# A decoder layer on eight cores: biases carried in row 0 of centred weights, one transposition of the maxima per tile, k halves shared between two engines

## The chip, the cores and the metric

The kernel runs on all eight cores of one Trainium2 chip. Each core takes an eighth of the batches and all the weights; the cores exchange nothing. The metric is device microseconds of the slowest core for one execution. A core has five instruction queues: PE (TensorE, matmuls), DVE (VectorE), ACT (ScalarE), POOL (GpSimd) and SP (SyncE, which here issues nearly all DMAs). Each runs its queue in order, and semaphores order them against each other.

## The reference, cut to what matters

`x` is [64, 64, 128]: per core 8 batches of 64 tokens, 512 tokens. One layer, everything float32:

```python
x = x + attn(layernorm(x)) # 16 heads of depth 8, rope over the heads, softmax, @ w_fc + b_fc
x = x + gate(layernorm(x)) # q * r, r = decayed running sum of ctx*ctx over the tokens (decay 0.9)
x = x + ffn(layernorm(x))  # below
# attn: qkv = x @ w_qkv + b_qkv;  out = softmax(q k^T / sqrt(8)) v;  out @ w_fc + b_fc
# ffn:  h = relu(x @ W1 + b1);  sel = argmax(softmax(h @ W2 + b2));
#       out = x @ expert_W[sel] + expert_b[sel]   (8 experts, one chosen per token)
```

`layernorm` has no scale and no shift: every row it makes sums to zero.

## The kernel before, in words

A core's 512 tokens are four tiles t = 0..3 of 128 tokens. `X`, `C` (ctx), `x1`, `x2` and `O` hold 128 tokens x 128 features a tile. For each tile:

- LN1: statistics on DVE (`spread(1)` L454, `mean(1)` L460), `widen1` L308 and `root1` L315 on POOL, the normalised tile `xn1` on DVE (tile 0, L465) or POOL (L321).
- PE turns `xn1` (`xT_turn` L886), then `project` makes q and k (L898), each followed by a second matmul of `one_row` with `b_sb` that adds the bias (L899), and v (L911). q and k are split into fp16 high and low halves (`hi` on ACT L712, `lo` on DVE L476), turned (L922), and copied to `qkT` (ACT L722, L726; DVE L482 for tile 0's k).
- Scores are computed twice: as ps_s (L929) for the row maxima (`maximum`, DVE L487), and transposed as ps_e (L969) for the exponentials. The maxima are turned, one transposition for each of two halves of the heads (`mT_turn` L978), copied by ACT with two copies (L733) and subtracted inside ps_e (L988). Then exp (ACT L739), `weigh` with V (L1007), division (DVE L495, L500), `attT` (L1015, L745).
- `project_out`: the product with w_fc (L1021), a matmul that adds X (L1022) and one that adds the output bias (L1023). v's bias is folded into that output bias. LN2's statistics read the result in PSUM and ACT copies it to `x1` (L751).
- LN2: `widen2` and `root2` on POOL, `gate` L508 and `add2` L514 on DVE. LN3 likewise gives `xn3` (L519).
- The experts: all eight are computed for every token (L1077) on top of a matmul that writes their biases (`expert_bias` L1066), and a one-hot mask (L526 to L543) chooses among them: `product` (L550, tiles 0 and 1) or `select` (L561, tiles 2 and 3) on DVE for the first four, ACT (L770) for the last four, folds on POOL (L328 to L346) or sums on PE (L1085).

The biases of w_fc, W2 and the experts enter in bf16: POOL splits each one into three bf16 parts (`out_top` to `expert_spread`, L189 to L279) and a matmul of ones with them adds them in.

The weights come in whole transfers of 128 partitions, one matrix row each, all in SP's queue (L195 to L218) but for `ident` in ACT's (L684). The small ones have other shapes: `b_sb`, `b_fc_sb` and `b2_sb` 3 rows each, `lower_sb` 24 rows, `shift_sb` and the three parts of `eb_sb` 8 rows each, `b1_sb` and `w2_sb` 64 rows. The order of every engine's work is written out by hand, one call a line, at the end of each engine's function. PE's list also holds `warm` and `idle`: matmuls on zeros (L862) that keep PE busy where it would wait.

## Time and profile before

| | |
|---|---|
| median of 3 runs | 53.51 us (53.45 to 53.63) |
| the profiled execution | 53.62 us |
| its span, first to last instruction of the slowest core | 51.8 us |
| PE, DVE, ACT, POOL busy | 45.6, 32.2, 25.0, 26.5 us |
| moved by DMA on this core | 1.88 MB, mean 36 GB/s |
| expert weights (512 KB), issue to landing | 5.5 us |

The profile is of one execution. The span leaves out 53.62 - 51.8 = 1.8 us around it. PE's busy time holds the matmuls on zeros, and the ends of matmuls are modelled, so a busy PE is not one at its limit. The chain of waits follows the last instruction back to what released it, step by step.

### The profile page before, as it was taken

Reading aid. Unit: us, or ns where it says so; the run is one execution under the profiler, and the core shown is the slowest. Engines: PE = TensorE matmul, PEld = TensorE weight load, DVE = VectorE, ACT = ScalarE, POOL = GpSimd, SP = SyncE. Lnnn points to the kernel's source line nnn. Section 1 sums busy time; section 2 is a strip of 40 time slices with the busy share of each in tenths; the row PEclk is TensorE's granted clock in tenths of the full one; section 3 lists DMA queues with packets and bytes.
Section 4 is the critical chain, followed back from the end, with each engine's and each line's share of the span. In section 5 each row is a group of like instructions: output and inputs, shape, how many; then the busy total and the mean of one; then the engine's idle time right before and its main releaser. Section 6 shows DMA issues by size and latency. Waiting matters only on the chain.

```text
span 51.8 us, 1809 instructions; the slowest of 8 cores (51.6 to 51.8 us)
## 1 busy us (share of the span) xinstructions
PE 45.6 (88%) x666; PEld 35.5 (69%) x666; DVE 32.2 (62%) x105; ACT 25.0 (48%) x76; POOL 26.5 (51%) x60
## 2 busy tenths in 40 slices
...
DMA packets 4014, 1.88 MB, mean 36 GB/s; under 512 B 768, under 2 KB 4006, under 8 KB 4006
## 3 DMA queue, kind: packets, MB, share of 16 engines
q1 hardware_dynamic: 3862, 1.71, 14.5%
...
q10 hardware_dynamic: 144, 0.07, 0.4%
...
HBM read 1.51 MB, written 0.26 MB: 34 GB/s over the span
## 4 chain that ended last, share of the span: by engine, by line
PE 38%; DVE 20%; POOL 14%; issue 7%; DMA 7%; SPq 4%; ACT 4%; DVEq 1%; POOLq 0%
DMA X<-in_x_dram 7%; PE ps_c L1007 6%; POOL rstd L315 5%; POOL xn L321 4%; DVE x L514 3%; DVE mine L561 3%; PE ps_k L1077 3%; PE ps_e L988 3%; DVE mx L487 2%; PE ps_s L911 2%; PE ps_c L1085 2%; PE ps_d L873 2%; PE ps_s L929 2%; POOL kv L301 2%; PE ps_e L969 2%
## 5 line engine op out<-in xcount | busy, mean ns | idle before, releaser
L308 POOL TENSOR_TENSOR ve<-mv,eps_sb 128x1 f32<-128x1 f32 x12 | 2.3, 191 | 19.0 <-DVE mv L460 19.0
L862 PE MATMUL ps_d<-still 128*128 128x256 f16 x42 | 8.0, 345 | 1.2 <-DVE still L409 1.0
L315 POOL TENSOR_TENSOR rstd<-ve,half 128x1 f32<-128x1 f32 x12 | 6.8, 563 | 0.8 <-POOL ve L308 0.2
L862 PEld LDWEIGHTS ps_d<-still 128*128 128x128 f16 x42 | 5.0, 125 | 3.0 <-DVE still L409 1.0
L487 DVE TENSOR_REDUCE mx<-ps_s 128x8 f32<-128x512 f32 x8 | 5.1, 685 | 1.9 <-PE ps_s L929 1.9
L1007 PEld LDWEIGHTS ps_c<-V,ET 128*64 128x64 f32 x128 | 4.1, 137 | 1.1 <-issue 0.8
L739 ACT ACTIVATE ET<-ps_e 128x512 f32<-128x512 f32 x8 | 4.7, 612 | 0.2 <-PE ps_e L988 0.2
L1007 PE MATMUL ps_c<-V,ET 128*64 128x18 f32 x128 | 4.6, 213 | 0.0
L1077 PE MATMUL ps_s<-ew_sb,x3T 128*128 128x256 f32 x16 | 4.4, 388 | 0.0
L770 ACT ACTIVATE mine<-ps_s,mask 128x128 f32<-128x128 f32 x8 | 2.3, 370 | 3.4 <-DVE mask L543 3.4
L745 ACT COPY attT<-ps_c 128x128 f32<-128x128 f32 x4 | 1.1, 268 | 5.1 <-PE ps_c L1015 5.1
L929 PE MATMUL ps_s<-qkT 32*64 32x64 f16 x128 | 3.5, 195 | 0.0
L969 PE MATMUL ps_e<-qkT 32*64 32x64 f16 x128 | 3.3, 192 | 0.0
L476 DVE TENSOR_TENSOR parts<-ps_k,parts 128x256 f16<-128x256 f32 x4 | 1.7, 424 | 2.6 <-ACT parts L712 2.5
L770 ACT ACTIVATE mine<-ps_k,mask 128x128 f32<-128x128 f32 x8 | 2.8, 377 | 1.0 <-DVE mask L543 1.0
L514 DVE SCALAR_TENSOR_TENSOR x<-gated,rstd,x 128x128 f32<-128x128 f32 x4 | 2.3, 584 | 1.5 <-POOL rstd L315 1.5
L703 ACT COPY xT<-ps_q 128x128 f32<-128x128 f32 x4 | 1.1, 280 | 4.1 <-PE ps_q L886 4.1
L733 ACT ACTIVATE mT<-ps_s 8x128 f16<-8x128 f32 x8 | 1.9, 262 | 2.1 <-PE ps_s L978 2.0
L1077 PEld LDWEIGHTS ps_s<-ew_sb,x3T 128*128 128x128 f32 x16 | 2.7, 191 | 0.2
L969 PEld LDWEIGHTS ps_e<-qkT 32*64 32x64 f16 x128 | 2.8, 107 | 0.0
L495 DVE RECIPROCAL rec<-ps_c 128x16 f32<-128x16 f32 x4 | 1.0, 255 | 2.7 <-PE ps_c L1007 2.6
L929 PEld LDWEIGHTS ps_s<-qkT 32*64 32x64 f16 x128 | 2.4, 105 | 0.4 <-issue 0.2
(141 smaller groups left out, 119.9 us busy)
## 6 DMA issues: line engine op xcount, KB each, us to landing
ew_sb<-in_L_ffn_expert_W_dram SPq DMA_DIRECT2D x1, 512.0 KB, 5.5
...
```

Source lines behind the costliest of these rows:

```text
L308: g.tensor_tensor(ve[:, n - 1, t, :], mv[:, n - 1, t, 1:2], eps_sb[:, :], ALU.add).then_inc(S[f"ve{n}"], 1)
L315: g.tensor_tensor(rstd[:, n - 1, t, :], ve[:, n - 1, t, :], half[:, :], ALU.pow).then_inc(S[f"rstd{n}"], 1)
L321: g.tensor_scalar(xn1[:, t, :], X[:, t, :], mv[:, 0, t, 0:1], rstd[:, 0, t, :], ALU.subtract, ALU.mult).then_inc(S["xn1_pool"], 1)
L487: v.tensor_reduce(mx[:, t, jj, :], ps_s[jj][:, :].rearrange("p (h s) -> p h s", s=T), AX_X, ALU.max).then_inc(S[f"mx{jj}"], 1)
L514: v.scalar_tensor_tensor(out=x2[:, t, :], in0=gated[:, t, :], scalar=rstd[:, 1, t, :], in1=x1[:, t, :], op0=ALU.mult, op1=ALU.add).then_in ...
L739: sc.activation(ET[:, t, jj, :, :].rearrange("p g t -> p (g t)"), ps_e[jj][:, :], ACT.Exp, scale=SCALE).then_inc(S[f"exp{jj}"], 1)
L770: sc.activation(mine[:, t, e, :], ps_y[t][1][:, P * i:P * i + P], ACT.Copy, scale=mask[:, t, e:e + 1]).then_inc(S["late"], 1)
L862: mm(ps[:, 0:WARM_COLS], still[:, 0:P], still[:, :], start=True, stop=True)
L929: return mm(ps[tok, at:at + T], qkT[rows, t, 0, g, tok], qkT[rows, t, 1, g, tok], stop=False, skip_group_check=True, **how)
L969: last = mm(ps_e[jj][T * h2:T * h2 + T, at:at + T], qkT[rows, t, 1, g, tok], qkT[rows, t, 0, g, tok], start=(g == 0 and b == 0), stop=Fals ...
L1007: last = mm(ps_c[tok, VCOL * pair:VCOL * pair + VCOL], ET[:, t, jj, g, tok], V[:, t, b, VCOL * pair:VCOL * pair + VCOL], start=True, stop= ...
L1077: mm(ps_y[t][half][:, two], x3T[:, t, :], ew_sb[:, 2 * n:2 * n + 2, :].rearrange("p e n -> p (e n)"), start=False, stop=True, skip_group_c ...
```

## The change

**Biases in row 0.** A normalised row sums to zero, so its first element is minus the sum of the others, and the row times W is the sum over k >= 1 of xn[k] (W[k] - W[0]). The first element is thus free. `xn1` and `xn3` get a constant 1 there (two memsets on POOL, and the normalisations write columns 1 to 127 only), and each weight matrix becomes W[k] - W[0] in rows 1 to 127 with its bias in row 0. So the bias matmuls of q, k (L899), of the experts (L1066) and of the logits are gone, with POOL's splitting into parts; v's bias is added to v itself. For W2 a spare hidden column of `w1_sb` is set to pass the constant on, and b2 stands in row 64 of `w2_sb`.

**How the centred weights are made.** `w_raw`, `w1_raw` and `ew_raw` get rows 1 to 127 of the matrix by one transfer on 127 partitions and the bias by another into partition 0. `w_row`, `w1_row` and `ew_row` get row 0 of the matrix on partitions 1 to 127 by a broadcast transfer, and zeros on partition 0. Then one subtraction: `center_qk` on DVE, `center_v` (two), `center_1` and `center_e` (four, each of two experts) on POOL.

**The output bias.** `with_bias` on POOL adds b_fc to X into `Xb`, four times; `add1` on DVE adds it to the product in PSUM and writes `x1`. The two extra matmuls of `project_out` and ACT's `x1` copy are gone.

**The maxima.** One transposition for both halves into 16 partitions and one copy by ACT, for each tile. `shift_sb` has a copy for each half; each subtraction reads all 16.

**Others.** DVE copies tile 1's k too. All four tiles use `select`, POOL sums the other four experts and adds the two halves for tiles 0 to 2. All orders are new.

```diff
-FOLDED = [0, 1]
-CHAINED = [2, 3]
-PAIRED = [2]
-K_DVE = [0]
-K_ACT = [1, 2, 3]
+OUT_POOL = [0, 1, 2]
+OUT_DVE = [3]
+PAIRED = [0, 1, 2]
+K_DVE = [0, 1]
+K_ACT = [2, 3]
...
         @block.sync
         def _(sp):
+            w_rest, e_rows = w_qkv[1:P, :], ew.rearrange("e k n -> k e n")
             sp.dma_start(X[:, 0, :], x_t[0]).then_inc(x_in[0], 16)
-            sp.dma_start(w_sb[:, 0:2 * P], w_qkv[:, 0:2 * P]).then_inc(w_in, 16)
-            sp.wait_ge(S["pad_b"], 1)
-            sp.dma_start(b_sb[0:BPARTS, :], row(b_qkv[0:2 * P]).to_broadcast([BPARTS, 2 * P])).then_inc(b_in, 16)
+            sp.dma_start(w_raw[1:P, 0:2 * P], w_rest[:, 0:2 * P]).then_inc(w_in, 16)
+            sp.dma_start(w_raw[0:1, 0:2 * P], row(b_qkv[0:2 * P])).then_inc(w_in, 16)
             sp.dma_start(X[:, 1, :], x_t[1]).then_inc(x_in[1], 16)
-            sp.dma_start(lower_sb[:, :], lower).then_inc(lower_in, 16)
-            sp.dma_start(w_sb[:, 2 * P:], w_qkv[:, 2 * P:]).then_inc(wv_in, 16)
+            sp.dma_start(w_raw[1:P, 2 * P:], w_rest[:, 2 * P:]).then_inc(wv_in, 16)
+            sp.dma_start(w_raw[0:1, 2 * P:], row(b_qkv[2 * P:])).then_inc(wv_in, 16)
+            sp.dma_start(w_row[1:P, 2 * P:], w_qkv[0:1, 2 * P:].to_broadcast([P - 1, P])).then_inc(wv_in, 16)
             sp.dma_start(X[:, 2, :], x_t[2]).then_inc(x_in[2], 16)
+            sp.dma_start(X[:, 3, :], x_t[3]).then_inc(x_in[3], 16)
             sp.wait_ge(S["pad_shift"], 1)
-            sp.dma_start(shift_sb[0:2 * QUADS, :, :], shift).then_inc(shift_in, 16)
-            sp.dma_start(X[:, 3, :], x_t[3]).then_inc(x_in[3], 16)
+            for jj in range(HALVES):
+                sp.dma_start(shift_sb[2 * QUADS * jj:2 * QUADS * jj + 2 * QUADS, jj, :, :], shift).then_inc(shift_in, 16)
             sp.dma_start(C[:, :, :], ctx_all).then_inc(c_in, 16)
             sp.dma_start(late_sb[:, :], late_consts).then_inc(late_in, 16)
             sp.dma_start(wfc[:, :], w_fc).then_inc(fc_in, 16)
-            sp.dma_start(bv_sb[:, :], column(b_qkv[2 * P:3 * P])).then_inc(fc_in, 16)
-            sp.dma_start(b_fc_sb[:, :], row(b_fc).to_broadcast([BPARTS, P])).then_inc(fc_in, 16)
-            for c in range(BPARTS):
-                sp.dma_start(eb_sb[EXPERTS * c:EXPERTS * c + EXPERTS, :], eb).then_inc(eb_in, 16)
-            sp.wait_ge(S["pad_ffn"], 3)
-            sp.dma_start(w1_sb[:, 0:HIDDEN], w1).then_inc(ffn_in, 16)
-            sp.dma_start(b1_sb[0:HIDDEN, :], column(b1)).then_inc(ffn_in, 16)
+            sp.dma_start(b_fc_all[:, :], row(b_fc).to_broadcast([P, P])).then_inc(fc_in, 16)
+            sp.dma_start(w1_raw[1:P, :], w1[1:P, :]).then_inc(ffn_in, 16)
+            sp.dma_start(w1_raw[0:1, :], row(b1)).then_inc(ffn_in, 16)
+            sp.dma_start(w1_row[1:P, :], w1[0:1, :].to_broadcast([P - 1, HIDDEN])).then_inc(ffn_in, 16)
+            sp.wait_ge(S["pad_ffn"], 2)
             sp.dma_start(w2_sb[0:HIDDEN, :], w2).then_inc(ffn_in, 16)
-            sp.dma_start(b2_sb[:, :], row(b2).to_broadcast([BPARTS, EXPERTS])).then_inc(ffn_in, 16)
-            sp.dma_start(ew_sb[:, :, :], ew.rearrange("e k n -> k e n")).then_inc(ew_in, 16)
+            sp.dma_start(w2_sb[HIDDEN:HIDDEN + 1, :], row(b2)).then_inc(ffn_in, 16)
+            sp.dma_start(ew_raw[1:P, :, :], e_rows[1:P]).then_inc(ew_in, 16)
+            sp.dma_start(ew_raw[0:1, :, :], eb.rearrange("(a e) n -> a e n", a=1)).then_inc(ew_in, 16)
+            sp.dma_start(ew_row[1:P, :, :], e_rows[0:1].to_broadcast([P - 1, EXPERTS, P])).then_inc(ew_in, 16)
             for t in range(tiles):
...
+            def center_v(h2):
+                pool.wait_ge(wv_in, 48)
+                pool.wait_ge(S["row_qkv"], 1)
+                pool.wait_ge(S["pad_wv"], 1)
+                to, raw, first_row = (a.rearrange("p (g h d) -> p h g d", h=2, d=DEPTH)[:, h2]
+                                      for a in (w_v[:, h2, :], w_raw[:, 2 * P:], w_row[:, 2 * P:]))
+                g.tensor_tensor(to, raw, first_row, ALU.subtract).then_inc(S["w_v"], 1)
+
+            def center_1(_):
+                pool.wait_ge(ffn_in, 80)
+                pool.wait_ge(S["row_1"], 1)
+                pool.wait_ge(S["pad_ffn"], 1)
+                g.tensor_tensor(w1_sb[:, 0:HIDDEN], w1_raw[:, :], w1_row[:, :], ALU.subtract).then_inc(S["w_1"], 1)
+
+            def center_e(n):
+                two = slice(2 * n, 2 * n + 2)
+                pool.wait_ge(ew_in, 48)
+                pool.wait_ge(S["row_e"], 1)
+                g.tensor_tensor(ew_sb[:, two, :], ew_raw[:, two, :], ew_row[:, two, :], ALU.subtract).then_inc(S["w_e"], 1)
+
+            def with_bias(t):
+                pool.wait_ge(x_in[t], 16)
+                pool.wait_ge(fc_in, 32)
+                g.tensor_tensor(Xb[:, t, :], X[:, t, :], b_fc_all[:, :], ALU.add).then_inc(S["xb"], 1)
...
+            center_v(0)
             widen1(1)
+            center_v(1)
             root1(1)
             widen1(2)
             norm1(1)
+            widen1(3)
             root1(2)
-            widen1(3)
             norm1(2)
             root1(3)
+            square_ctx(0)
+            with_bias(0)
             norm1(3)
-            square_ctx(0)
-            out_top(0)
-            expert_top(0)
-            out_left(0)
-            expert_left(0)
-            gate_top(0)
-            expert_next(0)
-            out_next(0)
-            expert_rows(0)
-            out_rows(0)
-            expert_spread(0)
-            gate_left(0)
-            gate_next(0)
-            gate_rows(0)
+            with_bias(1)
+            with_bias(2)
+            center_1(0)
+            with_bias(3)
+            center_e(0)
+            center_e(1)
+            center_e(2)
+            center_e(3)
...
+            def center_qk(_):
+                dve.wait_ge(w_in, 48)
+                dve.wait_ge(S["row_qkv"], 1)
+                v.tensor_tensor(w_sb[:, :], w_raw[:, 0:2 * P], w_row[:, 0:2 * P], ALU.subtract).then_inc(S["w_qk"], 1)
...
+            def add1(t):
+                dve.wait_ge(S["fc_ps"], t + 1)
+                dve.wait_ge(S["xb"], t + 1)
+                v.tensor_tensor(x1[:, t, :], ps_c[:, 2 * P:3 * P], Xb[:, t, :], ALU.add).then_inc(S["x1"], 1)
...
             def project_out(t):
                 pe.wait_ge(S["attT"], t + 1)
-                pe.wait_ge(fc_in, 48)
-                pe.wait_ge(S["o_rows"], 1)
-                mm(ps_c[:, 2 * P:3 * P], attT[:, t, :], wfc[:, :], start=True, stop=False)
-                mm(ps_c[:, 2 * P:3 * P], ident, X[:, t, :], start=False, stop=False)
-                mm(ps_c[:, 2 * P:3 * P], ones_rows[:, :], o_rows[:, :], start=False, stop=True).then_inc(S["fc_ps"], 1)
+                pe.wait_ge(fc_in, 32)
+                mm(ps_c[:, 2 * P:3 * P], attT[:, t, :], wfc[:, :], start=True, stop=True).then_inc(S["fc_ps"], 1)
...
-            def expert_bias(half):
-                es = slice(HALF_EXPERTS * half, HALF_EXPERTS * half + HALF_EXPERTS)
-
-                def stage(t):
-                    pe.wait_ge(S["eb_all"], 1)
-                    bank_free(t, half)
-                    mm(ps_y[t][half][:, :], ones_rows[:, :], eb_all[:, es, :].rearrange("p e n -> p (e n)"), start=True,
-                       stop=False, skip_group_check=True)
-                return stage
+                    pe.wait_ge(S["mine"], HALF_EXPERTS * (t - 2) + HALF_EXPERTS)
 
             def experts(n):
                 half, two = n // 2, slice(2 * P * (n % 2), 2 * P * (n % 2) + 2 * P)
 
                 def stage(t):
 
-                    pe.wait_ge(ew_in, 16)
+                    pe.wait_ge(S["w_e"], n + 1)
                     pe.wait_ge(S["x3T"], t + 1)
+                    bank_free(t, half)
                     mm(ps_y[t][half][:, two], x3T[:, t, :], ew_sb[:, 2 * n:2 * n + 2, :].rearrange("p e n -> p (e n)"),
-                       start=False, stop=True, skip_group_check=True).then_inc(S[("ya_ps", "yb_ps")[half]], 1)
+                       start=True, stop=True).then_inc(S[("ya_ps", "yb_ps")[half]], 1)
...```

The rest follows from it: the memsets for the padding, the normalisations' `[:, t, 1:]`, one `mT_turn` and `mT_copy` a tile, and the lists of calls for DVE, ACT and PE, with more `idle` matmuls on zeros in PE's.

SP's queue, the start of the program, before (`w_sb` the attention weights, `lower_sb` and `b_sb` small tables):

```order
L195 DMA X<-in_x_dram 128x128
L196 DMA w_sb<-in_L_attn_w_qkv_dram 128x256
L198 DMA b_sb<-in_L_attn_b_qkv_dram 3x256
L199 DMA X<-in_x_dram 128x128
L200 DMA lower_sb<-in_lower_dram 24x12
L201 DMA w_sb<-in_L_attn_w_qkv_dram 128x128
L202 DMA X<-in_x_dram 128x128
```

and now:

```order
L174 DMA X<-in_x_dram 128x128
L175 DMA w_raw<-in_L_attn_w_qkv_dram 127x256
L176 DMA w_raw<-in_L_attn_b_qkv_dram 1x256
L177 DMA X<-in_x_dram 128x128
L178 DMA w_raw<-in_L_attn_w_qkv_dram 127x128
L179 DMA w_raw<-in_L_attn_b_qkv_dram 1x128
L180 DMA w_row<-in_L_attn_w_qkv_dram 127x128
L181 DMA X<-in_x_dram 128x128
```

Two transfers of 128 partitions became three of 127 here, and `w_row<-` of 127x256 more stands in ACT's queue behind `ident`.

SP's queue, the last loads before the stores, before (both `w_sb` are of the ffn here, W1 and W2):

```order
L214 DMA w_sb<-in_L_ffn_W_dram 128x64
L215 DMA b_sb<-in_L_ffn_b_dram 64x1
L216 DMA w_sb<-in_L_ffn_W_dram 64x8
L217 DMA b_sb<-in_L_ffn_b_dram 3x8
L218 DMA ew_sb<-in_L_ffn_expert_W_dram 128x8x128
```

and now:

```order
L190 DMA w_raw<-in_L_ffn_W_dram 127x64
L191 DMA w_raw<-in_L_ffn_b_dram 1x64
L192 DMA w_row<-in_L_ffn_W_dram 127x64
L194 DMA w_sb<-in_L_ffn_W_dram 64x8
L195 DMA w_sb<-in_L_ffn_b_dram 1x8
L196 DMA ew_raw<-in_L_ffn_expert_W_dram 127x8x128
L197 DMA ew_raw<-in_L_ffn_expert_b_dram 1x1024
L198 DMA ew_row<-in_L_ffn_expert_W_dram 127x8x128
```

The expert weights were one transfer of 128 partitions; now they are two of 127 and one of one partition.

POOL's queue, from the last parts of the biases to tile 0's LN2 (`ve`, `rstd`), before:

```order
L254 TENSOR_TENSOR eb_rows<-eb_rest,eb_above 24x128
L297 TENSOR_TENSOR o_rows<-o_rest,o_above 3x128
L260 TENSOR_TENSOR eb_all<-eb_rows,lower_sb 24x1024
L270 TENSOR_TENSOR b_rest<-b_sb,b_above 3x8
L189 TENSOR_SCALAR b_above<-b_rest,lower_sb 3x8
L279 TENSOR_TENSOR b_rows<-b_rest,b_above 3x8
L308 TENSOR_TENSOR ve<-mv,eps_sb 128x1
L315 TENSOR_TENSOR rstd<-ve,half 128x1
```

and now:

```order
L244 TENSOR_TENSOR Xb<-X,b_fc_all 128x128
L268 TENSOR_SCALAR xn<-X,mv,rstd 128x127
L244 TENSOR_TENSOR Xb<-X,b_fc_all 128x128 x2
L233 TENSOR_TENSOR w_sb<-w_raw,w_row 128x64
L244 TENSOR_TENSOR Xb<-X,b_fc_all 128x128
L239 TENSOR_TENSOR ew_sb<-ew_raw,ew_row 128x256 x4
L255 TENSOR_TENSOR ve<-mv,eps_sb 128x1
```

The four subtractions on the expert weights (`center_e`, L239), which wait for all three expert transfers, stand ahead of the first `widen2` (L255): in POOL's queue LN2 of every tile comes behind them. Before, nothing on POOL waited for the expert weights.

## Rows read from the trace of the kernel before

**Rows 1.** The page: busy time and share of each engine.
```profile
PE 45.6 (88%) x666; PEld 35.5 (69%) x666; DVE 32.2 (62%) x105; ACT 25.0 (48%) x76; POOL 26.5 (51%) x60
```

**Rows 2.** The page: DMA queues, packets, MB, share of 16 engines' span.
```profile
DMA packets 4014, 1.88 MB, mean 36 GB/s; under 512 B 768, under 2 KB 4006, under 8 KB 4006
...
q1 hardware_dynamic: 3862, 1.71, 14.5%
...
q10 hardware_dynamic: 144, 0.07, 0.4%
```

**Rows 3.** DMA answer, 43.5 to 46 us: one tile's store, 128 rows.
```profile
q1 hardware_dynamic: 144, 0.07, 8.7%
```

**Rows 4.** DMA answer, 9.9 to 15.5 us: the expert weights and remains.
```profile
q1 hardware_dynamic: 1180, 0.53, 37.6%
...
ew_sb<-in_L_ffn_expert_W_dram SPq DMA_DIRECT2D x1, 512.0 KB, 5.5
```

**Rows 5.** Windows: PE, PEld, DVE, ACT, POOL busy; PEclk, DMA share, GB/s.
```profile
9.90:15.40 5.50, 4.69 (x97) 3.33 (x95) 2.23 (x5) 2.24 (x8) 5.12 (x10) 1.00 0.39 99
...
12.75:13.00 0.25, 0.25 (x2) 0.09 (x1) 0.00 (x0) 0.00 (x0) 0.25 (x1) 1.00 1.32 393
```

**Rows 6.** Timeline of SP: start us, us, the first load and the last.
```profile
0.73 0.38 SPq L195 DMA_DIRECT2D X<-in_x_dram  x1
...
9.90 0.40 SPq L218 DMA_DIRECT2D ew_sb<-in_L_ffn_expert_W_dram  x1
```

**Rows 7.** Timeline of POOL: end of the bias parts, tile 0's LN2.
```profile
19.18 0.19 POOL L279 TENSOR_TENSOR b_rows<-b_rest,b_above 3x8 bf16<-3x8 f32 x1
20.97 0.19 POOL L308 TENSOR_TENSOR ve<-mv,eps_sb 128x1 f32<-128x1 f32 x1 [1.59 <-DVE mv L460]
21.23 0.63 POOL L315 TENSOR_TENSOR rstd<-ve,half 128x1 f32<-128x1 f32 x1
```

**Rows 8.** Timeline of DVE: mean of LN1, add2 of tile 0, the last instruction.
```profile
4.20 0.18 DVE L460 BATCH_NORM_AGGREGATE mv<-st 128x2 f32<-128x6 f32 x1
...
21.97 0.35 DVE L514 SCALAR_TENSOR_TENSOR x<-gated,rstd,x 128x128 f32<-128x128 f32 x1 [0.52 <-POOL rstd L315]
23.45 1.29 DVE L487 TENSOR_REDUCE mx<-ps_s 128x8 f32<-128x512 f32 x2 [0.59 <-PE ps_s L929]
...
49.58 0.29 DVE L574 TENSOR_TENSOR O<-ps_c,mine 128x128 f32<-128x128 f32 x1 [0.21 <-PE ps_c L1085]
```

**Rows 9.** Groups by form: POOL and DVE operations (busy us, mean ns).
```profile
L337 POOL TENSOR_TENSOR folded<-folded 128x256 f32<-128x256 f32 x2 | 1.5, 727 | 0.1
...
L561 DVE SCALAR_TENSOR_TENSOR mine<-ps_q,mask,mine 128x128 f32<-128x128 f32 x3 | 1.1, 351 | 0.4
...
L550 DVE TENSOR_TENSOR mine<-ps_q,mask 128x512 f32<-128x512 f32 x1 | 0.7, 692 | 0.0
```

**Rows 10.** L862's answer, 1 to 7 us: duration ns min/median/max.
```profile
L862 PE MATMUL ps_d<-still x28: 272/421/421, 1.0 to 6.1; 128*128 128x256 f16 x28
```

**Rows 11.** The chain of waits in order of time: start us, us, what.
```profile
11.21 1.02 POOL kv L301
...
13.39 0.22 PE ps_s L978 x2
...
13.84 0.22 PE ps_k L899 x2
...
19.76 0.22 PE ps_c L1022 x2
19.98 0.06 PE ps_c L1023
...
33.47 0.22 PE ps_s L1066
...
42.66 0.48 DVE xn L519
```

More of the change, by code:

```diff
@@ L141, in decoder_layer @@
         mine = sb("mine", [P, tiles, EXPERTS, P])
-        folded = sb("folded", [P, tiles, HALF_EXPERTS, P])
+        folded = sb("folded", [P, tiles, 3, P])
         O = sb("O", [P, tiles, P])
@@ L185, in keys_ready @@
             return S["kT_act"], K_ACT.index(t) + 1
-        def take(eng, src, above, c, rows):
-            marks = lower_sb[0:rows, 2 * (rows > BPARTS) + c:2 * (rows > BPARTS) + c + 1]
-            return eng.tensor_scalar(above[:, c, :], src, marks, None, ALU.mult)
         block = stack.enter_context(nc.Block())
@@ L584, in _ @@
             clear(0)
-            clear_eb(0)
+            clear_ffn(0)
             v_sums(0)
+            clear_mT(0)
             v_ones(0)
+            clear_ffn(1)
             v_ones(1)
+            clear_ffn(2)
             stats1(0)
+            center_qk(0)
             mean1(0)
@@ L600, in _ @@
             kT_copy(0)
+            max1(0)
+            lo_q(1)
+            lo_k(1)
             max0(0)
-            max1(0)
-            out_bias(0)
-            lo_k(1)
-            lo_q(1)
-            invert(0)
-            divide(0)
+            kT_copy(1)
             max0(1)
@@ L611, in _ @@
             lo_k(2)
+            invert(0)
+            divide(0)
+            add1(0)
             stats2(0)
@@ L614, in _ @@
             gate(0)
+            max1(2)
+            max0(2)
+            invert(1)
             add2(0)
+            divide(1)
             stats3(0)
             mean3(0)
-            max0(2)
-            max1(2)
-            invert(1)
-            norm3(0)
-            divide(1)
             lo_k(3)
             lo_q(3)
+            norm3(0)
+            add1(1)
             stats2(1)
@@ L758, in relu @@
                 act.wait_ge(S["h_ps"], t + 1)
-                act.wait_ge(ffn_in, 64)
-                sc.activation(hT[:, t, :], ps_f[t][:, P:2 * P], ACT.Relu,
-                              bias=b1_sb[:, :]).then_inc(S["hT"], 1)
+                sc.activation(hT[:, t, :], ps_f[t][:, P:2 * P], ACT.Relu).then_inc(S["hT"], 1)
             def late_expert(i):
@@ L873, in decay_sum @@
                 mm(ps_d[:, :], decay, kv[:, :, :].rearrange("p t d -> p (t d)"), start=True, stop=True).then_inc(S["rs_ps"], 1)
-            def bias_v(_):
-                pe.wait_ge(fc_in, 48)
-                mm(ps_c[0:BPARTS, 0:P], bv_sb[:, :].to_broadcast([P, BPARTS]), wfc[:, :], start=True, stop=True).then_inc(S["bv_ps"], 1)
             def xT_turn(t):
@@ L891, in stage @@
                     if t == 0:
[L892 to L894 removed]
+                        pe.wait_ge(S["w_qk"], 1)
                     elif qk:
@@ L897, in stage @@
                     cols = slice(P * qk, P * qk + P)
-                    mm(ps, xT[:, t, :], w_sb[:, cols], start=True, stop=False)
-                    last = mm(ps, one_row[:, :], b_sb[:, cols], start=False, stop=True)
-                    last.then_inc(S[name], 1)
+                    mm(ps, xT[:, t, :], w_sb[:, cols], start=True, stop=True).then_inc(S[name], 1)
                 return stage
```

497 lines of the change are left out of this document (192 added, 305 removed).

## The prediction

> **What bounds the kernel now.** I read the page's busy times first, then the chain of waits in order of time, then the DMA views. PE is busy 88% of the span [rows 1], matmuls on zeros included. The chain hands over between engines with hardly a gap: POOL (kv, at 11.21), PE's stream of bias, score and expert matmuls, DVE's norms [rows 11]. So the kernel is bound by dependent steps on engines that are nearly full, and by no transfer: the last load, the expert weights, is issued at 9.90 [rows 6], lands 5.5 us later [rows 4], at 15.4, and its first reader is an expert matmul after x3T(0), beyond 22 us (x2(0) exists only after 21.97 [rows 8]). That slack of over 10 us is what the change spends.
>
> **How a transfer is spread, from the packet counts.** This decides everything, and the trace can be made to tell it. A transfer of 128 rows of one run makes 144 packets: one tile's store [rows 3] and the load of `ident`, alone in its queue [rows 2]. That is 16 more than its rows, as if each of 16 engines closed its share with one packet. The whole SP queue made 3862 [rows 2]. Its data packets can be counted from the code: X, w_sb (two pieces), late_sb, wfc, bv_sb and w1_sb are ten transfers of 128, b1_sb and w2_sb 64 each, C 512, ew_sb 1024, the stores 512, three small ones of 3 rows, four of 8, one of 24: 1280 + 128 + 512 + 1024 + 512 + 9 + 32 + 24 = 3521. That leaves 341 closing packets. The 18 transfers of 64 or 128 rows take 288 of them, and 53 remain for the eight small ones, not 128. 53 is 3 x 3 + 4 x 8 + 12: a transfer of 3 rows went over 3 engines, one of 8 over 8, one of 24 over 12. Hence a transfer is not always spread over 16. Two readings fit: equal shares, that is the largest number up to 16 that divides the rows (24 gives 12), or shares of rows/16 rounded up (24 in twos, 12 as well). For 127 rows they part altogether: 127 is prime, so equal shares leave one engine with all of it, while rounding up gives 16 engines 8 rows each, the last 7. No 127-row transfer is in this trace, so its price has to be bounded from both sides. I take equal shares, since every share that the counts show is an equal one.
>
> The Trainium skill (DMA: Bandwidth & Descriptors, "Why a DMA increments its semaphore by 16 and not by 1") states the first reading: the largest count up to 16 that divides the slowest dimension of both sides, so that 127 partitions go to one engine; the counts of 3, 8 and 12 above agree with it. It also tells of an exception with shares rounded up, for transfers issued from GpSimd, which these are not.
>
> **The load on that one engine.** The change makes eight transfers on 127 partitions. Bytes per partition: q and k weights 1024, their row 0 again 1024, v 512 + 512, W1 256 + 256, experts 4096 + 4096, together 11776; times 127 this is 1.50 MB. The two expert transfers are 1.04 MB of it, and the last in the queue. Beside it the engine has its sixteenth of the well-spread loads (X, C, late_sb, wfc, b_fc_all, ident: 0.79 MB, so 0.05 MB).
>
> What one engine moves per us of its own busy time: in the store 8.7% x 16 x 2.5 us = 3.48 us for 65.5 KB, 18.8 GB/s [rows 3]; in the stretch of the expert load 37.6% x 16 x 5.6 = 33.7 us for 0.53 MB, 15.7 GB/s [rows 4]; over the whole queue 14.5% x 16 x 51.8 = 120 us for 1.71 MB, 14.2 GB/s [rows 2]; in the densest quarter of a us 393 / 16 = 24.6 GB/s [rows 5]. The lower rates are from stretches in which 16 engines on each of eight cores compete; with one engine a core that is gone, so I take the store's 18.8: 1.55 MB / 18.8 = 82 us. The ends are 63 us (24.6) and 109 us (14.2). By a figure of the Trainium skill (same page, "Where 436 GB/s comes from", 435 GB/s over 16 ports) one engine's ceiling would be 27 GB/s, an estimate of 57 us instead of 82.
>
> The queue of heavy packets begins about 2 us into the span: the first issue is at 0.73 and takes 0.38 [rows 6], the weights are next. So the expert rows are complete at 2 + 82 = 84 us, where 15.4 was before. The rest of the loads come earlier and don't set the end: q and k weights by about 16 us (0.26 MB), v by 23, W1 by 28, and X and C between them, since each engine's share of X(1) is queued behind the 127 rows ahead of it.
>
> **From there to the end.** `center_e` stands ahead of every LN2 on POOL, so that no tile passes LN2 before 84, though its own data wouldn't need the experts. DVE's queue is stopped at add2(0), behind it norm3, divide(1) and all else; PE stops at the turn of att(1), ACT behind it.
> - Four centrings of 128x256: the nearest row is a POOL add of that size, 0.73 [rows 9]. 2.9 us, to 86.9.
> - widen2(0) and root2(0), from 20.97 to 21.86 before [rows 7]: 0.9, to 87.8.
> - From add2(0) to the end of the span before: 51.8 - 21.97 = 29.8 [rows 8]. Of this the maxima of tile 2 (1.29 in the same rows) and their surroundings are already done in the stall, about -2; removed bias matmuls on the path, about -1; `select` for tiles 0 and 1 (4 x 0.35 for 0.69 [rows 9]) +1.4 where DVE is on the path, hidden in part, +0.7; PE starts this stretch after some 50 us without work. Of the matmuls on zeros, with which PE starts the program, most took 421 ns, the quickest of the same shape 272 [rows 10], so I add 1, bounds 0 and 5. Together 28.5, bounds 25 and 33: to 116.3.
> - Around the span 1.8; the profiled execution stands 0.1 over the median: 116.3 + 1.8 - 0.1 = 118.
>
> **The parts of the change that hide.** In PE's stream a bias matmul pair costs 0.22 us on the chain (q, k), the X and output bias 0.28 a tile, an expert bias 0.22 [rows 11]: 8 x 0.22 + 4 x 0.28 + 8 x 0.22 = 4.6 us, of which the chain carries six pairs of q and k, one X and bias and three of the experts, 1.3 + 0.3 + 0.7 = 2.3 (all end before 84, or are counted above). One transposition for each tile fewer, 0.11 each [rows 11]. DVE's k copy of tile 1, the four `with_bias`, the memsets: all ahead of 84, nothing on the path. Cover gone, they would cost what they cost in the rivals.
>
> **Rivals.**
> - *Spread over 16, the change works as drawn; faster.* Rows 127 in shares of 8. Then the start slips: `center_qk` stands ahead of mean1(0) (at 4.20 [rows 8]) and waits for twice the bytes; 0.13 MB more at 99 to 393 GB/s [rows 5] is 0.3 to 1.3, say 1.0, and the subtraction about 0.4: +1.4. PE saves 2.3, and decay_sum(0), which held the first turn of the maxima until kv was there (11.21 + 1.02 [rows 11]), is moved back: -0.8; `select` +0.7: 53.5 - 1.0 = 52.5. For it: 24 rows in 12 shares fit it just as well. Against: it needs an uneven last share, of which no count shows one.
> - *Spread over 16, but the centring is late; slower.* The mechanism is POOL's order. ew_raw is the 21st transfer at 0.44 us a piece ((9.90 - 0.73) / 21 [rows 6]), so issued near 9.5; 0.52 MB more at 99 GB/s [rows 5] moves the landing from 15.4 to about 20, and 2.9 of centring end at 23, where widen2(0) was at 20.97 [rows 7]. With the start's +1.4 and little gained before: 55. It decides from the point where x1(0) is ready before 23.
> - *The forecast's slow case at another rate.* Not a rival but its range: 63 or 109 us for the load with 25 or 33 behind it give 96 and 149.
>
> **Chances.** One engine carries the 127 rows: 84%. Spread and faster: 9%. Spread and late: 7%. Under 0.3% either way (what a measurement of this kernel tells from no change) lie 3 of the last 16. So faster 7%, same 3%, slower 90%. The predicted time is the likeliest case's, 118 us; 96 to 145 leaves out the 16% of the rivals and a few of the slowest rates.
>
> **What would show it.** Right: DMA busy at about a sixteenth from 2 to over 80 us with 15 to 25 GB/s; the last load issued early but landing over 60 us later; POOL's longest wait at the first L239, ended by `ew_row`; the first L255 of LN2 3 us behind it; PE nearly empty from some 40 us on; 28 us from add2(0) to the end. Wrong: an ew_row that lands by 20 us; then POOL's wait at L239 of under 5 us and the length of the first stretch to mean1(0) tell the two rivals apart. A landing at the time forecast with a much shorter end would refute the 28.5, not the mechanism.

## The result, and the profile after

The changed kernel takes 114.29 us (median of 4 executions, 113.81 to 115.76), the one before 53.48 us beside it: 2.133 times as long, 95% interval 2.125 to 2.141. The forecast was 118 us. Ratios here compare executions in which no die fell behind; kernels for which too few were of that kind are given by the median of all their executions, and then the spans by core are read as well.

Engines and queues in the page after, beside [rows 1] and [rows 2]:

```profile
PE 52.3 (47%) x637; PEld 40.7 (36%) x637; DVE 31.0 (28%) x111; ACT 23.0 (20%) x65; POOL 24.4 (22%) x59
...
POOL 6000002049930000000000000000752223264550
PEclk9997555555559999955555555555555555999999
DMA  1100000261100000000000000000000000000011
GB/s 47 29 24 22 22 22 20 65 154 34 20 19 22 28 22 28 22 22 22 22 22 22 22 22 22 22 22 22 3 0 0 12 0 0 3 21 8 0 30 40
...
q1 hardware_dynamic: 4908, 2.38, 7.8%
```

DVE, ACT and POOL do less work than before, and the span has doubled. 22 GB/s stands in nearly every slice up to the 28th, with a DMA share that rounds to nothing. One slice is 2.8 us. Stretches of the same trace (core 3; columns as in [rows 5]):

```profile
40.00:79.00 39.00, 4.18 (x111) 3.47 (x104) 2.48 (x7) 3.07 (x10) 0.00 (x0) 0.60 0.07 22
79.40:83.00 3.60, 0.00 (x0) 0.00 (x0) 0.00 (x0) 0.00 (x0) 3.47 (x6) 0.50 0.00 0
83.00:88.00 5.00, 4.23 (x48) 3.58 (x50) 2.95 (x11) 2.65 (x6) 1.30 (x4) 0.50 0.00 0
88.00:94.00 6.00, 6.00 (x100) 5.37 (x99) 3.42 (x15) 0.88 (x4) 0.93 (x3) 0.50 0.02 5
94.00:112.00 18.00, 15.21 (x118) 12.06 (x116) 11.89 (x46) 7.36 (x25) 8.26 (x17) 0.96 0.05 16
```

For 39 us the DMA share is 0.07, about one engine of sixteen (0.0625), and the four compute engines do next to nothing. Then come 3.6 us of POOL alone, and 11 us in which PE works at a granted clock of 0.50, the lower of its two levels. The waits of that core:

```profile
POOL ew_sb L239 <- DMA ew_row<-in_L_ffn_expert_W_dram: 47.4, 1, 47.4
...
DVE x L451 <- POOL rstd L262: 40.6, 3, 39.3
...
DVE w_sb L363 <- DMA w_raw<-in_L_attn_b_qkv_dram: 15.0, 1, 15.0
```

And POOL's timeline where the second of them ends:

```profile
79.40 2.76 POOL L239 TENSOR_TENSOR ew_sb<-ew_raw,ew_row 128x256 f32<-128x256 f32 x4 [47.40 <-DMA ew_row<-in_L_ffn_expert_W_dram]
82.12 0.19 POOL L255 TENSOR_TENSOR ve<-mv,eps_sb 128x1 f32<-128x1 f32 x1
82.39 0.56 POOL L262 TENSOR_TENSOR rstd<-ve,half 128x1 f32<-128x1 f32 x1
```

So 79.4 us of loading, 2.8 of centring, 0.9 to add2(0) at 83.05, where it stood at 21.97 before [rows 8], and 29.4 from there to the end.

### The profile page after: what moved, and what is told of

It reads as the page before. It is cut to its first block, busy times and chain, and to the rows that moved or that the text cites. A ratio compares the mean times of both kernels' runs of the same rounds, so it can differ in the third digit from the quotient of the medians.

```text
span 112.4 us, 1738 instructions; the slowest of 8 cores (109.7 to 112.4 us)
## 1 busy us (share of the span) xinstructions
PE 52.3 (47%) x637; PEld 40.7 (36%) x637; DVE 31.0 (28%) x111; ACT 23.0 (20%) x65; POOL 24.4 (22%) x59
## 2 busy tenths in 40 slices
POOL 6000002049930000000000000000752223264550
DMA  1100000261100000000000000000000000000011
## 3 DMA queue, kind: packets, MB, share of 16 engines
q1 hardware_dynamic: 4908, 2.38, 7.8%
## 4 chain that ended last, share of the span: by engine, by line
issue 50%; PE 16%; DMA 15%; POOL 10%; DVE 6%; SPq 1%; ACT 0%; DVEq 0%; POOLq 0%
DMA w_raw<-in_L_attn_b_qkv_dram 15%; PE ps_c L912 3%; POOL rstd L262 2%; POOL xn L268 2%; DVE mine L490 2%; POOL ew_sb L239 2%; PE ps_k L970 2%; PE ps_e L894 2%; POOL Xb L244 1%; PE ps_s L970 1%; PE ps_e L876 1%; PE ps_c L925 1%; PE ps_c L978 1%; PE ps_c L920 1%; POOL ve L255 1%
## 5 line engine op out<-in xcount | busy, mean ns | idle before, releaser
L920 PE MATMUL ps_c<-ident,att 128*128 128x128 f32 x4 | 1.6, 389 | 39.2 <-DVE att L437 39.2
L239 POOL TENSOR_TENSOR ew_sb<-ew_raw,ew_row 128x256 f32<-128x256 f32 x4 | 2.8, 722 | 47.4 <-DMA ew_row<-in_L_ffn_expert_W_dram 47.4
L451 DVE SCALAR_TENSOR_TENSOR x<-gated,rstd,x 128x128 f32<-128x128 f32 x4 | 1.3, 328 | 40.6 <-POOL rstd L262 40.6
L776 PE MATMUL ps_d<-still 128*128 128x256 f16 x56 | 11.2, 357 | 1.1 <-DVE still L343 1.0
L255 POOL TENSOR_TENSOR ve<-mv,eps_sb 128x1 f32<-128x1 f32 x12 | 2.6, 216 | 29.4 <-DVE mv L397 29.4
L776 PEld LDWEIGHTS ps_d<-still 128*128 128x128 f16 x56 | 6.6, 125 | 3.5 <-DVE still L343 1.0
L797 PE MATMUL ps_q<-ident,xn 128*128 128x128 f32 x4 | 1.4, 353 | 13.4 <-DVE xn L402 13.4
L262 POOL TENSOR_TENSOR rstd<-ve,half 128x1 f32<-128x1 f32 x12 | 6.8, 564 | 0.7
L363 DVE TENSOR_TENSOR w_sb<-w_raw,w_row 128x256 f32<-128x256 f32 x1 | 0.4, 425 | 15.0 <-DMA w_raw<-in_L_attn_b_qkv_dram 15.0
L836 PE MATMUL ps_s<-qkT 32*64 32x64 f16 x128 | 4.5, 218 | 0.0
L970 PE MATMUL ps_s<-ew_sb,x3T 128*128 128x256 f32 x16 | 4.4, 391 | 0.0
L818 PE MATMUL ps_s<-w_v,xT 128*64 128x128 f32 x32 | 3.2, 326 | 2.7 <-POOL w_v L227 2.5
L876 PE MATMUL ps_e<-qkT 32*64 32x64 f16 x128 | 4.3, 221 | 0.0
L836 PEld LDWEIGHTS ps_s<-qkT 32*64 32x64 f16 x128 | 3.2, 125 | 2.1 <-issue 2.0
```

What stands on the lines that cost most here:

```text
L239: g.tensor_tensor(ew_sb[:, two, :], ew_raw[:, two, :], ew_row[:, two, :], ALU.subtract).then_inc(S["w_e"], 1)
L255: g.tensor_tensor(ve[:, n - 1, t, :], mv[:, n - 1, t, 1:2], eps_sb[:, :], ALU.add).then_inc(S[f"ve{n}"], 1)
L262: g.tensor_tensor(rstd[:, n - 1, t, :], ve[:, n - 1, t, :], half[:, :], ALU.pow).then_inc(S[f"rstd{n}"], 1)
L776: mm(ps[:, 0:WARM_COLS], still[:, 0:P], still[:, :], start=True, stop=True)
L818: last = mm(ps_s[1][T * h2:T * h2 + T, at:at + P], xT[:, t, T * b:T * b + T], w_v[:, h2, :], start=True, stop=True)
L836: return mm(ps[tok, at:at + T], qkT[rows, t, 0, g, tok], qkT[rows, t, 1, g, tok], stop=False, skip_group_check=True, **how)
```

## Experiments

Twelve kernels. "A core" is one of the eight, spans are from its first to its last instruction, and what is said of single cores is read from one profiled execution of each kernel.

### The number of engines that carry a transfer

**e1_split16.** Each transfer of rows 1 to 127 in two, of 112 and 15 partitions:

```diff
+        CUTS = [(1, 113), (113, 128)]
-            sp.dma_start(ew_row[1:P, :, :], e_rows[0:1].to_broadcast([P - 1, EXPERTS, P])).then_inc(ew_in, 16)
+            pieces(sp, lambda a, b: ew_row[a:b, :, :], lambda a, b: e_rows[0:1].to_broadcast([b - a, EXPERTS, P]), ew_in)
```

> The changed kernel, but each transfer of 127 partitions is issued as one of 112 and one of 15 partitions. Equal shares (my theory): 112 goes over 16 engines and 15 over 15, the queue is as it was before the change, the expert rows land near 21 us instead of 79, POOL's centring ends near 24, and the time falls from 114 to 52 to 56 us, my single figure being 54.5. Rival, that the repeated reading of one row (stride 0) is what was slow: the two broadcasts stay slow, the expert rows land beyond 40 us and the time stays over 75 us. Rival, that it is the double load as such: 1.0 MB more through 16 engines would give no more than 10 us, so over 62 us would speak for it.

Measured 58.97 us (58.41 to 60.97), so 55 of the 61 lost us are back with the same bytes. That is 3 us over the upper end of what was expected, and the last group of experiments is about the rest.

**e2_two_engines.** Only the two expert transfers cut, into 122 and 5 partitions.

> The changed kernel, but only the two expert transfers of 127 partitions are cut, into 122 (2 x 61) and 5. Equal shares: 122 rows go over two engines, 61 each, so each of the two takes half of the time (24.9 and 23.9 us before, now about 12.4 each), the expert rows land near 54.5 us instead of 79.3 and the time is 114.3 - 24.8 = 89.5 us. Rival, shares of rows/16 rounded up (122 in eights over 16 engines): landing near 33 us and a time under 72 us. Rival, that the number of rows doesn't matter but only the bytes: 114 us.

Measured 90.88 us, ratio 1.693 (1.681 to 1.704). Its stretch of loading, then POOL's centring (core 3):

```profile
50.00:55.00 5.00, 0.00 (x0) 0.00 (x0) 0.00 (x0) 0.00 (x0) 0.00 (x0) 0.50 0.15 45
```
```profile
55.52 2.76 POOL L245 TENSOR_TENSOR ew_sb<-ew_raw,ew_row 128x256 f32<-128x256 f32 x4 [23.46 <-DMA ew_row<-in_L_ffn_expert_W_dram]
```

45 GB/s instead of 22, the landing 23.9 us earlier (55.5 against 79.4), and the time 23.4 us shorter. If shares were rounded up, 127 rows would have gone over 16 engines already, and a cut into 122 and 5 would have gained nothing. The packets count the engines directly. In ACT's queue after, where 144 are those of `ident` [rows 2], the one transfer of 127 rows adds 128, its rows and a single closing packet:

```profile
q10 hardware_dynamic: 272, 0.20, 0.6%
```

In SP's queue, after, e1 and e2 in this order:

```profile
q1 hardware_dynamic: 4908, 2.38, 7.8%
```
```profile
q1 hardware_dynamic: 5118, 2.38, 17.3%
```
```profile
q1 hardware_dynamic: 4920, 2.38, 9.7%
```

With a closing packet for each engine, 112 + 15 partitions make 16 + 15 of them instead of 1, on the seven transfers of this queue 7 x 30 = 210 more: 4908 + 210 = 5118. 122 + 5 make 2 + 5 instead of 1, 2 x 6 = 12 more: 4920. Both come out to the packet.

**e3_center_late.** The transfers as in the change, `center_e` moved behind tile 1's LN3 in POOL's order.

```diff
-            center_e(0)
...
-            center_e(3)
             widen2(0)
...
             root3(1)
+            center_e(0)
...
+            center_e(3)
             widen2(2)
```

> The changed kernel with all transfers of 127 partitions as they are, but POOL's four subtractions on the expert weights stand behind tile 1's LN3 instead of ahead of tile 0's LN2. The landing stays near 79 us. Theory, that the place of the wait decides what comes behind it: LN2 and LN3 of tiles 0 and 1 go on, the stop moves to PE's first expert matmul, which then starts near 81.5 instead of 91.3 us, and with the same 21 us behind it the time is 104.5 us (102 to 107). Rival, that only the landing counts: 114 us, within 1.5.

Measured 105.04 us, ratio 1.956 (1.945 to 1.968), 9 us less than after. The wait is now PE's own:

```profile
PEld ps_k L970 <- POOL ew_sb L239: 34.7, 1, 34.7
```

POOL's place in the order cost those 9 us; the landing, 79.14 us in this kernel, costs nearly all of the rest.

**e4_split_late.** Both edits together.

> Both: transfers cut into 112 and 15 partitions, and the centring of the expert weights behind tile 1's LN3. If the centring ahead of LN2 costs anything once the transfers are spread, this is 1 to 2 us faster than the kernel with the cut alone: 53 us. If tile 0's attention is ready later than the centring is done anyway, the two are equal within 0.5 us; and if tile 0's experts now wait for the centring, it is slower by up to 1 us.

66.48 us (64.29 to 67.85): a clear miss, by 13 us. Once the rows land early, a late centring stands in PE's way itself:

```profile
PE ps_k L976 <- POOL ew_sb L245: 4.0, 1, 4.0
```

POOL starts it at 38.99, long after the landing. PE waits these 4.0 us in each of the eight cores, and goes on at the lower clock (core 2):

```profile
41.10:45.70 4.60, 4.57 (x19) 3.85 (x20) 2.06 (x10) 1.24 (x3) 1.68 (x3) 0.50 0.00 0
```

Against e1 this kernel loses 7.5 us; the wait is 4 of them, and what the lower clock behind it costs was not measured apart. The two edits do not add: one is a remedy only while the other fault is there.

### PE's clock in the tail

**e8_warm.** The changed kernel with 17 more matmuls on zeros, run while POOL centres:

```diff
             project_q(3)
+            idle(ps_d, "w_e", 1, 17)
             attT_turn(1)
```

> The changed kernel as it is, one transfer of 127 partitions and all, with 17 additional matmuls on zeros in PE's stream ahead of the turn of tile 1's attention, that run while POOL still centres the expert rows. Theory A (after its long idle time PE runs at the lower of its two clocks for 11 us of the tail, and that costs 3 to 5 us): about 110 us. Theory B (the tail is set by VectorE and ScalarE, PE's clock costs 1 us as forecast): 113 to 114 us.

110.56 us, ratio 2.056 (2.040 to 2.073): 3.7 us less than the changed kernel, with more work in it (core 7):

```profile
80.70:86.00 5.30, 4.64 (x39) 3.31 (x40) 1.57 (x6) 0.70 (x2) 3.93 (x8) 0.58 0.00 0
86.00:92.00 6.00, 6.00 (x133) 5.42 (x134) 5.05 (x21) 3.01 (x9) 1.81 (x6) 1.00 0.02 5
...
84.13 0.35 DVE L451 SCALAR_TENSOR_TENSOR x<-gated,rstd,x 128x128 f32<-128x128 f32 x1 [40.43 <-POOL rstd L262]
```

The granted clock is 1.00 where it was 0.50, and 133 matmuls fit into the 6 us that held 100. The expert matmul took 669 ns in the tail after, and 400 ns here:

```profile
L970 PE MATMUL ps_k<-ew_sb,x3T 128*128 128x256 f32 x4 | 2.3, 669 | 0.0
```
```profile
L970 PE MATMUL ps_k<-ew_sb,x3T 128*128 128x256 f32 x4 | 1.3, 400 | 0.0
```

From add2(0) to the end of the span it is 109.1 - 84.13 = 25.0 us instead of 29.4.

### What was left of e1_split16

In e1's slowest core PE stands still for 3.4 us in the middle of a stage, waiting for nothing that the trace shows, and does the next 3.9 us at the lower clock (core 4):

```profile
PE ps_c L918 <- issue: 3.4, 1, 3.4
...
19.70:23.10 3.40, 0.01 (x2) 0.01 (x2) 1.16 (x3) 0.00 (x0) 1.46 (x3) 0.81 0.18 37
23.10:27.00 3.90, 3.90 (x48) 3.50 (x48) 0.55 (x2) 0.95 (x3) 1.32 (x2) 0.50 0.02 4
```

Four of e1's eight cores show such a stop, of 0.5 to 3.4 us; none does before. The theory: PE's next instructions are late. Queue 8 carries 5 packets of 16 KB, marked `instruction`, in each kernel. They go with PE's place in its program and not with the time: the first starts when PE has begun 222 to 232 matmuls and weight loads in the eight cores of the changed kernel, at 28 to 30 us, and 252 to 271 in those of the kernel before, at 11 to 14 us. In e1's four cores with a stop it starts at 333 to 416. A second fault was seen at the start, where DVE waits for q's and k's weights ahead of mean1(0).

**e5_qk_late, e6_mid, e7_mid_gate.** Each is the one before it and one edit:

```diff
-            center_qk(0)
             mean1(0)
             norm1(0)
+            center_qk(0)
```

for e5 on DVE;

```diff
-            center_e(0)
...
             root3(0)
+            center_e(0)
...
             widen2(1)
```

for e6 on POOL, all four of them; and for e7 on SP, ahead of the issue of the row pieces:

```diff
+            sp.wait_ge(S["e_ps0"], 1)
             pieces(sp, lambda a, b: ew_row[a:b, :, :], lambda a, b: e_rows[0:1].to_broadcast([b - a, EXPERTS, P]), ew_in)
```

> The cut of e1_split16 (every row piece moved as 112 + 15 partitions) and, on VectorE, the centring of the q and k weights placed behind the first norm of tile 0 instead of ahead of its mean. Theory A (part of what e1_split16 still loses is the start: its first mean waits 2.5 to 3.0 us for the centring of q and k): the start comes back by 1.5 to 2 us, 57 us, and PE is not idle for 1.9 us before the first turn of x. Theory B (all of the rest is the late instruction fetch of PE behind the expert loads): 59 us, as e1_split16 (58.97). If q and k then are needed before they are centred, the loss only moves: 59 to 60.

> e5_qk_late, and the centring of the expert weights on POOL placed between root3(0) and widen2(1), later than in e1_split16 and earlier than in e4_split_late. Theory A (the rows of the experts land at some 21.6 us and POOL, waiting for them, holds back what stands behind): one to two us less than e5_qk_late, 55 to 56. Theory B (PE's instruction fetch behind the expert loads is the rest): the same as e5_qk_late within 0.5 us.

> e6_mid, and SP issues the loads of the expert rows only when PE has begun tile 0's passes (a wait on SP). Theory A (PE's fetch of instructions stands behind the expert loads in the DMA engines and stalls PE for 0.5 to 3.4 us in the weigh matmuls, and the pause brings its clock down): the fetch comes before the loads again, no pause without a wait, 52 to 54 us and a spread between cores under 1.5 us. Theory B (the fetch is late for another reason): no change against e6_mid, or 1 us more for the later loads.

Measured 56.58 (54.02 to 58.26), 58.8 (57.33 to 59.72) and 61.55 us (59.81 to 62.57). e5 came out as its theory A, and half of its cores end within 50.6 us, where the kernel before has 51.6. e6 went the wrong way and fits neither of its theories: none of its cores stops for more than 0.2 us without a wait, so a late fetch is not what it lost by. In core 5 of both, tile 1's LN2 starts on POOL 1.2 us later in e6, right behind the centring (30.21 against 28.99 us); whether that is all of the 2.2 us was not tested. e7 was expected to be the best and is the worst, and is the most telling. Now every one of the eight cores stops, for 3.2 to 4.7 us, in another stage (core 5):

```profile
PE ps_s L843 <- issue: 4.0, 1, 4.0
...
25.18 0.28 PE L843 MATMUL ps_s<-qkT 32*64 32x64 f16 x12
29.42 0.26 PE L843 MATMUL ps_s<-qkT 32*64 32x64 f16 x2 [3.96 <-issue]
```

The DMA queues of that core, first from 25 to 26.9 us, then from 26.9 to 29 us:

```profile
DMA packets 357, 0.17 MB, mean 91 GB/s; under 512 B 19, under 2 KB 357, under 8 KB 357
q1 hardware_dynamic: 357, 0.17, 46.5%
```
```profile
DMA packets 74, 0.05 MB, mean 23 GB/s; under 512 B 12, under 2 KB 73, under 8 KB 73
q1 hardware_dynamic: 73, 0.03, 6.6%
q8 instruction: 1, 0.02, 2.7%
```

In this core no instruction packet starts until the row pieces are nearly through, at 27.15; PE goes on 2.3 us later. The wait on SP had moved those pieces to 21 to 27 us, on top of a later fetch, and the stop moved with them. Up to that packet PE had begun this much (columns as in [rows 5]):

```profile
0.00:27.15 27.15, 21.43 (x329) 15.73 (x330) 12.22 (x39) 10.94 (x27) 11.23 (x32) 0.87 0.36 85
```

659 matmuls and weight loads: the same 659 stand before the second packet in all eight cores of e7, at 22.4 to 27.2 us, and in the one core of e5 that stops, at 22.5 us. In the cores of the kernels before and after it is 473 to 534. In twelve of the thirteen stops of e1, e5 and e7 PE goes on 2.2 to 2.6 us after the packet has started, in the other 3.4. The stops of e1, and four in e4, all come after 416 of them, where the first packet is the late one. So PE stops at one of two fixed places in its program when the packet that it needs is late. That the row pieces hold the packet back rests on the times, on their moving together in e7 above all, and not on a trace of a single DMA engine: in other cores packets also start while pieces still run (in e1's core 1 at 17.2 us, with pieces until 21.5). So theory A's cause is right as far as the packet goes, and its remedy was wrong: a load put off from one fetch meets the next.

**e9_row_once, e10_row_mid.** e5 and e6 with the expert row copied once to a contiguous 4 KB in memory, and spread from there: 127 pieces of 4 KB for 1016 of 512 bytes.

```diff
+            sp.dma_start(ew_one.rearrange("k (e n) -> k e n", n=P), e_rows[0:1]).then_inc(one_in, 16)
...
+            sp.wait_ge(one_in, 16)
+            pieces(sp, lambda a, b: ew_row[a:b, :, :].rearrange("p e n -> p (e n)"), lambda a, b: ew_one[0:1, :].to_broadcast([b - a, EXPERTS * P]), ew_in)
```

> e5_qk_late, with the expert row laid once in memory as 4 KB in a piece and spread from there over the partitions, so that its 1016 pieces of 512 bytes become 127 of 4 KB. Theory A (the pause of PE without a wait is its third or second fetch of instructions, held behind the long tail of small expert pieces; e7_mid_gate only moved the tail, to 21 to 27 us, and the pause of 4.0 us with it): the tail is gone by 19 us, the pause of 2.2 us of the slow cores goes, 52 to 54 us and all cores within 1.5 us. Theory B (the bytes count, not the pieces, or the fetch is late of itself): as e5_qk_late, 56 to 57 us.

> e9_row_once with the centring of the experts on POOL between root3(0) and widen2(1), as in e6_mid. Theory A (where the rows land early, POOL no longer waits for them in either place, so the place costs only its own 2.8 us): within 1 us of e9_row_once. Theory B (e6_mid was 2.2 us slower than e5_qk_late because the centring stands there in the way of widen2(1)): 1 to 2 us slower than e9_row_once.

56.0 us (52.51 to 56.8) and 56.9 us (55.58 to 58.52). No core of e9 stops for more than 0.3 us without a wait; but in e5 it was one core only, and e6, which keeps the 512-byte pieces, has none either, so this does not show that larger pieces are the remedy. The median moved by 0.6 us, within the spread: in three of its four executions one to four cores still end at 52 to 55 us. In the profile it is now a landing at the start that sets them (core 3, which ends at 53.6):

```profile
POOL w_v L236 <- DMA w_row<-in_L_attn_w_qkv_dram: 6.9, 1, 6.9
```

e9's time is that of its theory B, the missing stop that of its theory A; neither is shown. e10 is 0.9 us above e9, with ranges that overlap, and decides nothing.

**e11_joined, e12_own_rows.** Two ways to a lighter start. e11 is e9 with q, k and v brought together; e12 is e5 with the repeated row replaced by the rows themselves, which keeps every size and count. e12 leaves out the centring that the layer needs: it subtracts each weight row from itself and so does not compute the layer.

```diff
-            pieces(sp, lambda a, b: w_raw[a:b, 0:2 * P], lambda a, b: w_qkv[a:b, 0:2 * P], w_in)
+            pieces(sp, lambda a, b: w_raw[a:b, :], lambda a, b: w_qkv[a:b, :], w_in)
```

and for e12, on each of the four repeated rows:

```diff
-            pieces(act, lambda a, b: w_row[a:b, 0:2 * P], lambda a, b: w_qkv[0:1, 0:2 * P].to_broadcast([b - a, 2 * P]), w_in)
+            pieces(act, lambda a, b: w_row[a:b, 0:2 * P], lambda a, b: w_qkv[a:b, 0:2 * P], w_in)
```

> e9_row_once, with the q, k and v parts of the weights, of their bias and of their row each brought by the same transfer: 1536 bytes in a piece instead of 1024 and 512, 254 pieces and five transfers fewer at the start. The slow cores of e9_row_once (53.6 against 49.3 us) were those whose v row landed late. Theory A (what is left is the start's many transfers): the slow cores go, slowest core under 51 us, 51 to 53 us in all, under the 53.5 of the kernel before. Theory B (the start is slow because eight cores fetch one row 112 times each, whatever the pieces): as e9_row_once, 56 us.

> e5_qk_late, in which each transfer that repeats row 0 of a weight over the partitions reads instead the rows themselves, as many pieces of the same size from as many addresses; what is subtracted is then not the first row, so this kernel computes something else than the reference. Theory A (reading one row 127 times is what makes the DMA engines slow at the start and in the tail of the experts): 51 to 53.5 us and all cores alike. Theory B (the number of pieces is what costs): as e5_qk_late, 56 to 57 us, cores from 50 to 54.

53.77 us (52.88 to 55.7) for e11 and 53.85 us (52.27 to 54.35) for e12, each a little above its theory A and well under its theory B. The ratio of e11 to the kernel before is 0.987 (0.982 to 0.993), but it stands on two of five executions, and the median of all five is 0.3 us over the 53.51 beside it. So e11 beats the changed kernel by 60 us, and is level with the kernel before. The cores of its profile:

```profile
core 0: 48.7 us, clock 1.000
core 1: 52.4 us, clock 0.935
core 2: 50.6 us, clock 0.962
core 3: 49.8 us, clock 1.000
core 4: 50.4 us, clock 0.966
core 5: 49.7 us, clock 1.000
core 6: 49.0 us, clock 1.000
core 7: 51.0 us, clock 0.967
```

Core 1 is late because the weights are (3.4 us of DVE's and 3.2 of PE's time waiting for `w_raw` and `w_sb`), and then pays again in clock:

```profile
DVE w_sb L369 <- DMA w_raw<-in_L_attn_b_qkv_dram: 3.4, 1, 3.4
...
PE ps_q L813 <- DVE w_sb L369: 3.2, 1, 3.2
...
PEclk9999996555579999999999999999999999999999
```

e12 against e5 says that reading one row 127 times costs by itself: 2.7 us in the median, and the middle one of all its cores' spans is 49.3 instead of 50.6 us. The expert rows show it in every profiled core: POOL starts on them at 18.6 to 21.1 us in e12, at 21.3 to 23.4 in e5, each time behind a wait for their landing. `b_fc_all`, one row read 128 times, was left as it was in e12, and the slow core of its profile is one that waits for it; that is a hint and was not tested. Which of its two gains e11 made, fewer pieces or fewer repeated reads, is not separated either.

## Why the prediction was right, and where not

**Equal shares: right.** The 3, 8 and 12 engines read from the closing packets [rows 2, 3] left two rules open, and the reason given for the one chosen, that every counted share is an equal one, holds for both (24 rows in twos are equal shares too). The choice was right, but those rows did not force it. The 272 packets of ACT's queue, e1 and e2 decide it, in time, in GB/s and to the packet. It is the rule of the Trainium skill (DMA: Bandwidth & Descriptors, "Why a DMA increments its semaphore by 16 and not by 1"), and the traces agree with it here for 3, 8, 24, 127, 122, 112, 15 and 5. With it fall the two rivals that spread 127 rows over 16 engines, 52.5 and 55 us. The hope behind the change falls too: even with the spread mended, e1 is 5.4 us slower than before.

**The engine's rate: mis-sized.** The step took 18.8 GB/s from a store and got 82 us of loading from 2 us on, to 84. The trace gives 22 GB/s in the long stretch and 79.4. The store's 3.48 us of engine time [rows 3] was taken with sixteen engines busy; the text said that their competition would be gone, and took a rate of theirs all the same. The densest quarter of a us [rows 5], 24.6, was the nearer row. Over the whole load the mean is 1.55 MB in 77.4 us, 20 GB/s, and two errors hide in it: the two expert transfers took 24.9 and 23.9 us (the expectation of e2), 49 together where the forecast had 56 (84 less W1's 28), and what stands ahead of them was through near 30.5 us, 2.5 later than forecast. By the Trainium skill (same page, "Where 436 GB/s comes from"), 435 GB/s over 16 ports, an estimate of one engine's ceiling is 27 GB/s; with pieces of 512 bytes this case reaches 22 on one and 45 on two.

**"The last load issued early": wrong.** SP's queue after:

```profile
29.49 22.84 SPq L197 DMA_DIRECT2D ew_raw<-in_L_ffn_expert_b_dram  x1
52.37 0.35 SPq L198 DMA_DIRECT2D ew_row<-in_L_ffn_expert_W_dram  x1
```

The prediction wanted the last load issued early and landed over 60 us later. SP sat 22.84 us on the issue ahead of it, and 9.37 us on one near the start (L179), so `ew_row` was issued at 52.37 and landed 27 us later. The end did not move by it, since one engine had to carry all these bytes in any order. The loads that go over 16 engines did move: C was issued at 21.66 us, in e1's core 4 at 6.49.

**The early landings: 1 to 2 us late.** The forecast was about 16 for q and k and 23 for v. The centring of q and k starts at 18.16, and of v at 23.89.

**The centring and LN2: right.** 2.9 and 0.9 us forecast, 2.8 and 0.9 measured.

**From add2(0) to the end: 28.5 forecast, 29.4 measured, out of two wrong terms.** PE's slow start was put at 1 with bounds 0 and 5; e8 shows 3.7 us in the median and 4.4 in the profiled spans. [Rows 10] held the ratio, 421 ns to 272 for one shape, but I spread it over a few matmuls, while the trace has the lower level for 11 us. The other terms were -2, -1 and +0.7, together -2.3; with the clock restored the stretch is 25.0 instead of 29.8 us, so they were worth -4.8. Two misses of 2.5 to 3.5 us hid each other; that the sum came within 1 us is luck.

**The sum.** In the span: 116.3 forecast, 112.4 measured. The difference of -3.9 is -4.6 at the landing, -0.1 at the centring, and +0.9 in the tail. The time came out 3.7 us under the forecast, of which the rate is more than all.

**The rivals' prices: too low.** The first rival, at 52.5 us, gave 1.4 us to the start, where moving one centring gave back 2.4 us in the median (e5 against e1), and saw nothing of PE's instruction packets behind the row pieces, nor of the price of reading one row 127 times. The second rival's mechanism, centring ahead of widen2(0), is there in e1: core 1 has its first LN2 at 24.75 us instead of 20.97 and yet ends in 51.1 us. It had priced this as its whole loss.

## What to carry to other kernels

Before taking row 0 off a matrix that is loaded on 128 partitions, look at how 127 is divided: every transfer of this case went to as many engines, up to 16, as share its rows out evenly, and 112 + 15 costs one issue more where 127 leaves fifteen of sixteen engines out. The closing packets of the page's queues tell the number of engines without an experiment. And when a load is put off to make room, list what else will use the DMA engines at its new time, the instruction packets included.
